# Left products in halves of their columns, and layer passes spread over all steps, in a recommendation kernel

## The chip, the cores and the metric

The kernel runs on one core of a Trainium2 chip. The metric is the device time of one execution in microseconds, the median of the runs; the times below are of three runs. A profile is one more execution, read from its hardware trace.

## The reference

```python
e = jnp.stack([tbl_0[ids[:, 0]], ..., tbl_39[ids[:, 39]]], axis=1)   # (2048, 40, 32), tables of 1000 to 125000 rows
vi, vj = e[:, I], e[:, J]                                            # all 780 pairs of fields i < j
z = jnp.einsum('bke,kef,bkf->bk', vi, W, vj)                         # W is (780, 32, 32)
h = jnp.concatenate([z, dense_ctx], axis=1)                          # (2048, 796)
h = jnp.maximum(h @ W_top1 + b_top1, 0.0)                            # 512
h = jnp.maximum(h @ W_top2 + b_top2, 0.0)                            # 256
y = h @ W_top3                                                       # 1
```

All of it is float32. For each row of the batch 40 embeddings are looked up, each pair of fields goes through a 32x32 matrix of its own, and three layers follow.

## The kernel before, in words

The batch of 2048 is cut into four tiles of 512 rows. The 40 fields are cut into ten chunks of four; chunk c's embeddings of a tile lie as a 128x512 tensor (four fields of 32 on the partitions, the rows of the batch along the free axis). Chunks 0 to 2 hold fields of small tables ("hot"), chunks 3 to 9 the others ("cold").

*Getting embeddings.* A hot chunk is looked up on TensorE: one-hot matrices are compared on VectorE (`compare` in the vector block) or, some, made by two passes of ScalarE (`compare` in the scalar block, lines 528 and 531), and are multiplied with the table in three bfloat16 pieces (`look_up`, line 672). `on_act` says which of the one-hots ScalarE makes. The sum stands in the PSUM bank `aux_ps`, which ScalarE copies to SBUF (line 555). Cold chunks are gathered by GpSimd's indirect DMAs, 16 for each chunk and tile, strictly in order, tile by tile and chunk by chunk (lines 494 and 507), into six slots of `rows`. In tile 0 TensorE turns a gathered chunk (line 729), in tiles 1 to 3 VectorE does, in 32x32 blocks (`block_turn`, line 628), which waits until the chunk has landed. Row numbers for tiles 1 to 3 are worked out by VectorE in `find_rows` (line 633), seven instructions together.

*Groups.* The pairs of a tile are done in 50 groups, 200 in all, of up to four units; a unit is 128 partitions of products. A whole unit multiplies one field of chunk m, 32 rows of the array, with the 32x128 weights of the four fields of chunk c (`transform`, line 695). In a mixed unit each of the four fields has a left field of its own, as four products of 32x32 weights (line 700). 160 groups are of four whole units; the mixed ones have four or three units. Two units share a `t_ps` slot of two banks, and there are three slots. VectorE multiplies a slot with the right-hand embeddings (`products`, line 618), and TensorE sums over the 32 dimensions with a matrix of ones (`sum_products`, line 716) into `z_ps`, two groups behind the products. Each float32 matmul runs as two passes over its columns.

*Order.* `work()` writes the order of TensorE's, VectorE's and ScalarE's work down once, in `PLAN`; each engine walks through it and does its own part. After group k of a tile stand the extra steps of that place: look-ups and turns in tile 0, block turns at `TURN_AT` and `NEXT_TURN_AT`, and in tiles 1 to 3 the layers of the tile before, at places that `LAYERS` lists. A layer's pass is four matmuls of 32 weight columns side by side, over 512 rows of the batch (`hid1`, line 737; `hid2`, line 744; `out_row`, line 759). `hid1` has four parts of seven passes, `hid2` two of four, and the output row two. All parts use the bank `aux_ps`, one after the other; ScalarE takes each with its bias and Relu (lines 563 and 567). Tile 0 has 58 of the groups (the hot groups of tiles 0, 1 and 2 among them), tiles 1 and 2 have 46, tile 3 has 50.

*Tail.* After the last group the layers of tile 3 run with full 128x128 weights (`last_hid1`, line 749, 4 parts of 7 passes; `last_hid2`, line 753), each part in a bank of `t_ps`.

Of the kernel before, what the change touches and what calls it, by code (L numbers as in the profile page):

```python
# [9 lines left out]
ALU = mybir.AluOpType  # L10
ACT = mybir.ActivationFunctionType

P = 128
# [3 lines left out]
TB = 512  # L17
# [88 lines left out]
def work():  # L106

    plan, groups = [], []

    def group(n, of):  # L110
        groups.append((n, of))
        plan.append(("t", len(groups) - 1, 0, 0))
        if len(groups) > SUMS_BEHIND:
            plan.append(("z", len(groups) - 1 - SUMS_BEHIND, 0, 0))

    plan.extend(("hot", 0, c, k) for c in range(HOT) for k in range(ROW_BLOCKS[c]))
    steps = beside_first_tile()
    for k, (n, of) in enumerate(first_tile()):
        group(n, of)
        plan.extend(steps[k])  # L120
    for n in range(1, TILES):
        steps = steps_of(n)
        for k, of in enumerate(later_tile(n)):
            group(n, of)
            plan.extend(steps[k])
    plan.extend(("z", g, 0, 0) for g in range(len(groups) - SUMS_BEHIND, len(groups)))
    return plan, groups


# [53 lines left out]


def steps_of(n):

    steps = [[] for _ in later_tile(n)]
    for c, k in TURN_AT[n].items():
        steps[k].append(("block", n, c, 0))
    if n + 1 < TILES:  # L190
        for c, k in NEXT_TURN_AT.items():
            steps[k].append(("block", n + 1, c, 0))
    for (kind, m), (first, counts) in LAYERS.items():
        done = 0
        for k, many in enumerate(counts):
            steps[first + k] += [(kind, n - 1, m, done + x) for x in range(many)]
            done += many
    return steps


PLAN, GROUPS = work()
# [2 lines left out]

def ends_job(kind, n, c, k):

    return (kind == "turn" or (kind == "hot" and k == ROW_BLOCKS[c] - 1)
            or (kind == "hid1" and k == Z_BLOCKS - 1)
            or (kind == "hid2" and k == HID1 // P - 1) or (kind == "out" and k == HID2 // P - 1))


JOBS = [(kind, n, c) for kind, n, c, k in PLAN if ends_job(kind, n, c, k)]
# [83 lines left out]
def dlrm_tower_kernel(nc, x, out):  # L296
# [3 lines left out]
    with ctx:  # L300
# [124 lines left out]
        def _(sp):  # L425
# [43 lines left out]
            sp.dma_start(w1[:, :, :], x["w1"]).then_inc(mlp_loaded, 16)  # L469
            sp.dma_start(w2[:, :, :], x["w2"]).then_inc(mlp_loaded, 16)  # L470
            for n in range(TILES):
                sp.wait_ge(aux_taken, (JOB["out", n, 0] if n < TILES - 1 else len(JOBS) + 6) + 1)
# [40 lines left out]
        def _(act):  # L513
# [60 lines left out]


            fills = len(FILLS)
            for m in range(HID1 // P):
                act.wait_ge(aux_filled, fills + m + 1)
                nc.scalar.activation(h1[:, m, :], last_bank(m), ACT.Relu, bias=b1[:, m:m + 1]).then_inc(aux_taken, 1)
            for m in range(HID2 // P):  # L580
                act.wait_ge(aux_filled, fills + HID1 // P + m + 1)
                nc.scalar.activation(h2[:, m, :], last_bank(HID1 // P + m), ACT.Relu,
                                     bias=b2[:, m:m + 1]).then_inc(aux_taken, 1)
            act.wait_ge(aux_filled, fills + HID1 // P + HID2 // P + 1)
# [4 lines left out]
        def _(dve):  # L589
# [40 lines left out]
            def find_rows():  # L630
                dve.wait_ge(cold_ids_loaded, 32)
                for c in range(COLD):
                    nc.vector.tensor_scalar(row_of[:, c, :], cold_ids[:, c, :], base[:, c:c + 1], None,
                                            ALU.add).then_inc(rows_known, 1)

            split(FIRST[0], 0, first_loaded[0])
            compare(0)
# [5 lines left out]
            for kind, n, c, k in PLAN:  # L643
                if kind == "hot":
                    j = HOT_STEP[n, c, k] + AHEAD_DVE
                    if j < len(HOT_STEPS):
                        tile, chunk, row_block = HOT_STEPS[j]
                        if tile == 0 and chunk > 0 and row_block == 0:
                            split(blocks_of(chunk), chunk + 1, raw_loaded[chunk])
                        if not ON_ACT[j]:  # L650
                            compare(j)
                elif kind == "t":
                    products(n)
                    if n == ROWS_FOUND_AT:
                        find_rows()
                elif kind == "block":
                    block_turn(n, c)

        @block.tensor
        def _(pe):  # L660
# [19 lines left out]
            def transform(g):  # L680
# [5 lines left out]
                for u, (unit, _) in enumerate(units):  # L686
# [44 lines left out]
                last.then_inc(aux_filled, 1)  # L731


            def hid1(n, m, t):
                for q in range(PER):
                    at = slice(m * P + q * DIM, m * P + (q + 1) * DIM)
                    last = nc.tensor.matmul(aux_ps[q * DIM:(q + 1) * DIM, :], w1[:, t, at], z_place(n, t),  # L737
                                            start=(t == 0), stop=(t == Z_BLOCKS - 1), tile_position=(0, q * DIM))
                return last

            def hid2(m, t):
                for q in range(PER):
                    at = slice(m * P + q * DIM, m * P + (q + 1) * DIM)
                    last = nc.tensor.matmul(aux_ps[q * DIM:(q + 1) * DIM, :], w2[:, t, at], h1[:, t, :],  # L744
                                            start=(t == 0), stop=(t == HID1 // P - 1), tile_position=(0, q * DIM))
                return last

# [13 lines left out]
                                            tile_position=(0, q * DIM))  # L761
                return last

            for kind, n, c, k in PLAN:
                if kind == "hot":
                    look_up(n, c, k)
                elif kind == "t":
                    transform(n)
                elif kind == "z":
                    sum_products(n)  # L770
                elif kind == "turn":
                    turn(n, c)
                elif kind != "block":
                    if k == 0:
                        pe.wait_ge(aux_taken, JOB[kind, n, c])
                        if kind == "hid1" and c == 0:
                            pe.wait_ge(mlp_loaded, 16 * 5)
                            pe.wait_ge(z_taken, Z_ORDER[n, Z_BLOCKS - 1] + 1)
                            pe.wait_ge(dense_loaded[n], 16)
                    last = hid1(n, c, k) if kind == "hid1" else hid2(c, k) if kind == "hid2" else out_row(k)  # L780
                    if ends_job(kind, n, c, k):
                        last.then_inc(aux_filled, 1)

            pe.wait_ge(prod_made, PAIRS_BEFORE[NG])
            pe.wait_ge(dense_loaded[TILES - 1], 16)
            for m in range(HID1 // P):
                for t in range(Z_BLOCKS):
                    if m == 0 and t == Z_BLOCKS - 1:
                        pe.wait_ge(z_taken, len(Z_ENDS))
                    last = last_hid1(m, t)  # L790
                last.then_inc(aux_filled, 1)
            for t in range(HID1 // P):
                pe.wait_ge(aux_taken, len(JOBS) + t + 1)
                for m in range(HID2 // P):
                    last = last_hid2(m, t)
                    if t == HID1 // P - 1:
                        last.then_inc(aux_filled, 1)
            for t in range(HID2 // P):
                pe.wait_ge(aux_taken, len(JOBS) + HID1 // P + t + 1)
                last = out_row(t)  # L800
            last.then_inc(aux_filled, 1)

# [14 lines left out]
```

## Time and profile before

| | us |
|---|---|
| median of three runs | 657.98 |
| the three runs | 657.37, 657.98, 659.66 |
| the profiled execution | 658.21 |
| its span, first to last instruction | 656.4 |
| TensorE busy | 633.1 |
| VectorE busy | 527.2 |
| GpSimd busy | 432.3 |
| ScalarE busy | 161.0 |

The span is shorter than the time of the execution by what lies before its first and behind its last instruction. A busy time is the union of an engine's instructions; TensorE's matmuls overlap, and one that runs beside others counts once. Mean granted clock of TensorE over the span: 0.992 of 2.4 GHz.

### The profile page before, as it was taken

To read this page: it belongs to the slowest core of one execution; us is meant where nothing else is said; L and a number is where in the kernel's file an instruction comes from. 1 tells how busy PE (TensorE), PEld (TensorE's weight loads), DVE (VectorE), ACT (ScalarE), POOL (GpSimd) and SP (SyncE) were. 2 spreads that over 40 slices of the span, in tenths; PEclk is the share of its full clock that TensorE was granted. 3 is DMA by queue.
4 is the path that set the end of the run, shared out by engine and by line. 5 is a ranking of instruction groups with operands and counts; after the bars stand their busy time and mean duration, and the time that the engine had idled before them with its cause. 6 is when DMAs were issued, how large, how long until landed. Compare 5 with 4: busy or idle time off the path is not lost.

```text
span 656.4 us, 13899 instructions
## 1 busy us (share of the span) xinstructions
PE 633.1 (96%) x6164; PEld 182.8 (28%) x6164; DVE 527.2 (80%) x513; ACT 161.0 (25%) x184; POOL 432.3 (66%) x452
## 2 busy tenths in 40 slices
PE   4679999999999999999999999999999999999998
PEld 1323333333333222222222222222222222222243
DVE  6759889999998988888889788878888888888800
ACT  2678677568560000000010000000100000000001
POOL 4777777777777777777777777777777777700000
PEclk9789999999999999999999999999999999999999
DMA  8923131201012311101111110111111110100000
GB/s 225 323 41 82 33 59 18 44 14 16 14 16 67 106 15 16 15 14 14 14 14 16 15 15 14 14 15 14 15 15 14 17 14 15 14 4 2 1 0 0
DMA packets 24204, 22.50 MB, mean 34 GB/s; under 512 B 8320, under 2 KB 22544, under 8 KB 24016
## 3 DMA queue, kind: packets, MB, share of 16 engines
q0 software_dynamic: 14336, 7.37, 8.5%
q1 hardware_dynamic: 9392, 13.76, 7.2%
q8 instruction: 48, 0.79, 0.5%
q10 hardware_dynamic: 416, 0.49, 0.5%
q14 instruction: 12, 0.10, 0.1%
HBM read 21.58 MB, written 0.01 MB: 33 GB/s over the span
## 4 chain that ended last, share of the span: by engine, by line
PE 93%; ACT 3%; DVE 2%; issue 2%; DMA 1%; ACTq 0%; DVEq 0%
PE z_ps L716 29%; PE t_ps L695 27%; PE aux_ps L737 11%; PE aux_ps L672 10%; PE t_ps L700 7%; PE t_ps L749 4%; PE aux_ps L744 3%; PE t_ps L753 1%; ACT onehot L528 1%; DVE prod L618 1%; DMA numbers_raw<-in_hot 1%; ACT onehot L531 1%; PE aux_ps L729 1%; PE aux_ps L759 0%; DVE onehot L604 0%
## 5 line engine op out<-in xcount | busy, mean ns | idle before, releaser
L507 POOL DMA_INDIRECT rows<-in_tables,row_of x336 | 318.6, 948 | 102.4 <-issue 102.1
L618 DVE TENSOR_TENSOR prod<-t_ps,et_odd 128x1024 f32<-128x1024 f32 x180 | 207.5, 1201 | 40.1 <-PE t_ps L695 37.9
L618 DVE TENSOR_TENSOR prod<-t_ps,et_even 128x1024 f32<-128x1024 f32 x180 | 207.5, 1198 | 31.3 <-PE t_ps L695 27.7
L716 PE MATMUL z_ps<-prod,pick_sb 128*32 128x512 f32 x1560 | 212.9, 605 | 0.0
L494 POOL DMA_INDIRECT rows<-in_tbl,ids_all x112 | 113.4, 1013 | 41.2 <-issue 33.8
L695 PE MATMUL t_ps<-et_hot,w 32*128 32x512 f32 x704 | 103.7, 640 | 0.7 <-ACT et_even L558 0.7
L716 PEld LDWEIGHTS z_ps<-prod,pick_sb 128*32 128x32 f32 x1560 | 31.6, 108 | 154.6 <-DVE prod L618 105.9
L528 ACT ACTIVATE onehot<-ids,numbers_raw 128x1024 bf16<-128x1024 int16 x54 | 61.5, 1139 | 26.6 <-PE aux_ps L672 25.1
L672 PE MATMUL aux_ps<-onehot,numbers_raw 128*32 128x512 bf16 x392 | 46.1, 403 | 15.1 <-DVE onehot L604 8.4
L531 ACT ACTIVATE onehot<-onehot 128x1024 bf16<-128x1024 bf16 x54 | 57.1, 1057 | 1.7
L604 DVE TENSOR_SCALAR onehot<-ids,numbers_raw 128x2048 bf16<-128x2048 int16 (+1 forms) x77 | 53.1, 727 | 4.0 <-PE aux_ps L672 4.0
L737 PE MATMUL aux_ps<-z_even,w 128*32 128x512 f32 x384 | 54.2, 593 | 0.0
L618 DVE TENSOR_TENSOR prod<-t_ps,et_hot 128x1024 f32<-128x1024 f32 (+1 forms) x40 | 42.7, 1112 | 11.8 <-PE t_ps L700 9.5
L535 ACT ACTIVATE z_odd<-z_ps 128x512 f32<-128x512 f32 x12 | 7.2, 597 | 165.1 <-PE z_ps L716 165.1
L695 PEld LDWEIGHTS t_ps<-et_hot,w 32*128 32x128 f32 x704 | 29.5, 183 | 63.6 <-DVE prod L618 35.7
L672 PE MATMUL aux_ps<-onehot,rest 128*32 128x512 bf16 x392 | 46.2, 404 | 0.0
L672 PE MATMUL aux_ps<-onehot,low 128*32 128x512 bf16 x392 | 45.9, 401 | 0.0
L695 PE MATMUL t_ps<-et_even,w 32*128 32x512 f32 x288 | 45.4, 640 | 0.2 <-DVE prod L618 0.2
L695 PE MATMUL t_ps<-et_odd,w 32*128 32x512 f32 x288 | 44.4, 640 | 0.0
L535 ACT ACTIVATE z_even<-z_ps 128x512 f32<-128x512 f32 x12 | 7.2, 597 | 123.4 <-PE z_ps L716 123.4
L737 PE MATMUL aux_ps<-z_odd,w 128*32 128x512 f32 x192 | 27.5, 593 | 0.0
L744 PE MATMUL aux_ps<-h,w 128*32 128x512 f32 x192 | 25.0, 592 | 0.0
(45 smaller groups left out, 300.0 us busy)
## 6 DMA issues: line engine op xcount, KB each, us to landing
ids<-in_hot_ids SPq DMA_DIRECT2D x12, 512.0 KB, 6.4
rows<-in_tables,row_of POOLq DMA_INDIRECT x336, 2.4
rows<-in_tbl,ids_all POOLq DMA_INDIRECT x112, 2.4
w<-in_w SPq DMA_DIRECT2D x1, 1792.0 KB, 7.4
w<-in_pairs SPq DMA_DIRECT2D x2, 576.0 KB, 10.5
w<-in_pairs SPq DMA_DIRECT2D x2, 448.0 KB, 8.5
numbers_raw<-in_hot SPq DMA_DIRECT2D x1, 640.0 KB, 9.5
w<-in_pairs SPq DMA_DIRECT2D x2, 320.0 KB, 7.2
```

Of the source, the lines that this page charges most:

```text
L494: nc.gpsimd.indirect_dma_start(rows[:, q % ROW_SLOTS, b, s * DIM:(s + 1) * DIM], None, x[f"tbl_{field}"], bass.IndirectOffsetOnAxis(ap=ids ...
L507: nc.gpsimd.indirect_dma_start(rows[:, q % ROW_SLOTS, b, first:first + DIM], None, x["tables"], bass.IndirectOffsetOnAxis(ap=row_of[:, c - ...
L528: nc.scalar.activation(to, ids16[:, u % IDS_SLOTS, fields, :], ACT.Abs, bias=minus_row_number[:, k:k + 1]).then_inc(distance_made, 1)
L531: nc.scalar.activation(to, to, ACT.Relu, bias=1.0, scale=-1.0).then_inc(onehot_made_act, 1)
L604: nc.vector.tensor_scalar(onehot[:, j % ONEHOT_SLOTS, first:PER, :], ids16[:, u % IDS_SLOTS, first:PER, :], row_number[:, k:k + 1], None, ...
L618: nc.vector.tensor_tensor(prod[:, g % PROD_SLOTS, 2 * half:2 * half + size, :], ps[:, 0:size, :], et(n, right).unsqueeze(1).to_broadcast([ ...
L672: last = nc.tensor.matmul(aux_ps[s * DIM:(s + 1) * DIM, :], piece[part][:, BLOCKS_BEFORE[c] + k, s, :], onehot[:, j % ONEHOT_SLOTS, s, :], ...
L695: last = nc.tensor.matmul(to, w[rows_a, W_AT[right, m], :], et(n, m)[rows_a, :], start=True, stop=True, tile_position=(a * DIM, 0))
L700: last = nc.tensor.matmul(to[rows_s, :], w[rows_a, W_AT[right, right], rows_s], et(n, m)[rows_a, :], start=True, stop=True, tile_position= ...
L716: last = nc.tensor.matmul(z_ps[col * DIM:(col + 1) * DIM, :], pick[:, slot, :], prod[:, g % PROD_SLOTS, u, :], start=(g == column[0]), sto ...
L737: last = nc.tensor.matmul(aux_ps[q * DIM:(q + 1) * DIM, :], w1[:, t, at], z_place(n, t), start=(t == 0), stop=(t == Z_BLOCKS - 1), tile_po ...
L744: last = nc.tensor.matmul(aux_ps[q * DIM:(q + 1) * DIM, :], w2[:, t, at], h1[:, t, :], start=(t == 0), stop=(t == HID1 // P - 1), tile_pos ...
```

## The change

- A whole unit's product with 32x128 weights becomes two with 32x64 weights, side by side in the array.
- `LAYERS` and `steps_of` go. `beside_later_tiles` hands out one step of layer work for each of the 142 groups of tiles 1 to 3, in one stream through the tiles. After three whole passes the next inner pass is split into two halves of the batch, each in a step of its own. The output row's two sums come in one step. The stream ends with six of the seven passes of the first part of `hid1` of tile 3, beside the last groups; the seventh runs in the tail, between passes of the second part.
- `on_act` no longer names one-hots of chunks 1 and 2 of tile 0 and of chunk 0 of tile 1: those five are compared by VectorE.
- `find_rows` does one chunk after each of the groups 8 to 14, in place of all seven after group 24.
- Waits: the first part of `hid1` waits for each block of z before the pass that reads it, not for the last block before its first pass.

```diff
-ROWS_FOUND_AT = 24
+ROWS_FOUND_FROM = 8
...
-    few = {(0, 1): (3,), (0, 2): (1, 5), (1, 0): (1, 5), (1, 1): (2, 6), (1, 2): (2, 6)}
+    few = {(1, 1): (2, 6), (1, 2): (2, 6)}
...
-LAYERS = {("hid1", 0): (3, (1,) * 7), ("hid1", 1): (11, (1,) * 7), ("hid1", 2): (19, (1,) * 7),
-          ("hid1", 3): (27, (1,) * 7), ("hid2", 0): (35, (1,) * 4), ("hid2", 1): (39, (1,) * 4),
-          ("out", 0): (44, (1, 1))}
...
+WHOLE_PASSES = 3
...
+def passes():
+    for n in range(TILES):
+        for kind, parts, sums in (("hid1", HID1 // P, Z_BLOCKS), ("hid2", HID2 // P, HID1 // P)):
+            for m in range(parts):
+                for t in range(sums):
+                    if n == TILES - 1 and t == Z_BLOCKS - 1:
+                        return
+                    yield kind, n, m, t, 0 < t < sums - 1
+        yield "out", n, 0, 0, False
...
+def spread_passes():
+    whole = 0
+    for kind, n, m, t, can_split in passes():
+        if kind == "out":
+            yield [(kind, n, m, (x, None)) for x in range(HID2 // P)]
+        elif whole >= WHOLE_PASSES and can_split:
+            yield [(kind, n, m, (t, 0))]
+            yield [(kind, n, m, (t, 1))]
+            whole = 0
+        else:
+            yield [(kind, n, m, (t, None))]
+            whole += 1
...
+def beside_later_tiles():
+    layers = spread_passes()
+    for n in range(1, TILES):
+        turns = {k: (n, c) for c, k in TURN_AT[n].items()}
+        if n + 1 < TILES:
+            turns |= {k: (n + 1, c) for c, k in NEXT_TURN_AT.items()}
+        for k, _ in enumerate(later_tile(n)):
+            yield next(layers, []) + ([("block", *turns[k], 0)] if k in turns else [])
...
-                        last = nc.tensor.matmul(to, w[rows_a, W_AT[right, m], :], et(n, m)[rows_a, :],
-                                                start=True, stop=True, tile_position=(a * DIM, 0))
+                        for half in range(2):
+                            cols = slice(half * P // 2, (half + 1) * P // 2)
+                            last = nc.tensor.matmul(to[cols, :], w[rows_a, W_AT[right, m], cols], et(n, m)[rows_a, :],
+                                                    start=True, stop=True, tile_position=(a * DIM, half * P // 2))
...
+                    last = nc.tensor.matmul(aux_ps[q * DIM:(q + 1) * DIM, rows_b], w1[:, t, at],
+                                            z_place(n, t)[:, rows_b], start=(t == 0), stop=(t == Z_BLOCKS - 1),
+                                            tile_position=(0, q * DIM))
...
+                if kind == "hid1" and m == 0 and half != 1:
+                    if n == 0 and t == 0:
+                        pe.wait_ge(mlp_loaded, 16 * 5)
+                    if t == 0:
+                        pe.wait_ge(dense_loaded[n], 16)
+                    pe.wait_ge(z_taken, Z_ORDER[n, t] + 1)
...
-            for m in range(HID1 // P):
+            for t in range(Z_BLOCKS - 1):
+                last_hid1(1, t)
+            layer("hid1", TILES - 1, 0, Z_BLOCKS - 1, None)
+            last_hid1(1, Z_BLOCKS - 1).then_inc(aux_filled, 1)
+            for m in range(2, HID1 // P):
```

## Rows read from the trace of the kernel before

**Rows 1.** Windows (stretch, length, busy us by engine, clock, DMA): start, tiles 2, 3.

```profile
8.40:37.40 29.00, 22.32 (x294) 10.26 (x294) 23.22 (x32) 19.31 (x20) 22.65 (x21) 0.88 0.95 268
351.00:480.60 129.60, 129.60 (x1196) 32.63 (x1192) 109.17 (x100) 7.99 (x13) 97.91 (x105) 1.00 0.10 14
480.60:621.70 141.10, 141.10 (x1312) 35.84 (x1308) 118.92 (x108) 8.75 (x15) 72.36 (x77) 1.00 0.08 11
```

**Rows 2.** Timeline (start us, length us, engine), TensorE, steps with a pass.

```profile
306.33 1.14 PE L695 MATMUL t_ps<-et_hot,w 32*128 32x512 f32 x8
307.40 1.07 PE L716 MATMUL z_ps<-prod,pick_sb 128*32 128x512 f32 x8
308.29 1.04 PE L737 MATMUL aux_ps<-z_even,w 128*32 128x512 f32 x8
309.26 0.71 PE L695 MATMUL t_ps<-et_odd,w 32*128 32x512 f32 x4
```

**Rows 3.** Timeline, VectorE beside the last groups of tile 3.

```profile
609.67 11.02 DVE L618 TENSOR_TENSOR prod<-t_ps,et_odd 128x1024 f32<-128x1024 f32 x10 [0.21 <-PE t_ps L695]
```

**Rows 4.** GpSimd's gathers of tiles 1 to 3; their landing; one of tile 0.

```profile
L507 POOL DMA_INDIRECT rows<-in_tables,row_of x336: 940/944/1327, 155.4 to 575.2; - x168
...
DMA to landing us min/median/max: 2.2/2.4/3.3
...
30.64 0.94 POOL L494 DMA_INDIRECT rows<-in_tbl,ids_all  x1 [0.30 <-issue]
```

**Rows 5.** Timeline of GpSimd and VectorE around chunk 7 of tile 2.

```profile
395.36 0.95 POOL L507 DMA_INDIRECT rows<-in_tables,row_of  x1 [0.30 <-issue]
...
402.29 0.70 DVE L628 STREAM_TRANSPOSE et_even<-rows 128x512 f32<-128x512 f32 x1
```

**Rows 6.** Timeline around chunk 4 of tile 3.

```profile
475.30 0.94 POOL L507 DMA_INDIRECT rows<-in_tables,row_of  x1 [0.30 <-issue]
...
478.05 0.40 PE L759 MATMUL aux_ps<-h,w 128*1 128x128 f32 x8
478.38 1.11 PE L700 MATMUL t_ps<-et_even,w 32*32 32x512 f32 x24
...
481.76 0.70 DVE L628 STREAM_TRANSPOSE et_odd<-rows 128x512 f32<-128x512 f32 x1
482.38 4.60 DVE L618 TENSOR_TENSOR prod<-t_ps,et_odd 128x1024 f32<-128x1024 f32 x4
...
484.68 1.06 PE L716 MATMUL z_ps<-prod,pick_sb 128*32 128x512 f32 x6
485.67 0.65 PE L700 MATMUL t_ps<-et_hot,w 32*32 32x512 f32 x7
```

**Rows 7.** Matmul records (min/median/max ns), and timeline of a mixed group.

```profile
L695 PE MATMUL t_ps<-et_hot,w x8: 587/640/692, 306.3 to 306.9; 32*128 32x512 f32 x8
...
L700 PE MATMUL t_ps<-et_odd,w x32: 587/598/612, 254.5 to 255.1; 32*32 32x512 f32 x32
...
254.52 1.16 PE L700 MATMUL t_ps<-et_odd,w 32*32 32x512 f32 x32
255.61 1.07 PE L716 MATMUL z_ps<-prod,pick_sb 128*32 128x512 f32 x8
```

**Rows 8.** The start: a page group, the chain's wait, ScalarE's copy.

```profile
L672 PE MATMUL aux_ps<-onehot,numbers_raw 128*32 128x512 bf16 x392 | 46.1, 403 | 15.1 <-DVE onehot L604 8.4 <-issue 3.6 <-ACT et_hot L555 3.1
...
38.58 3.72 issue
...
41.61 0.58 ACT L555 ACTIVATE et_hot<-aux_ps 128x512 f32<-128x512 f32 x1
```

**Rows 9.** Group of VectorE's compares (count, busy us, mean ns).

```profile
L604 DVE TENSOR_SCALAR onehot<-ids,numbers_raw 128x2048 bf16<-128x2048 int16 (+1 forms) x77 | 53.1, 727 | 4.0 <-PE aux_ps L672 4.0
```

**Rows 10.** Timeline of TensorE, start and end of the tail's first layer.

```profile
621.74 1.13 PE L749 MATMUL t_ps<-z_hot,w 128*128 128x512 f32 x2
...
645.88 7.03 PE L753 MATMUL t_ps<-h,w 128*128 128x512 f32 x16
```

More of the change, by code:

```diff
@@ L120, in work @@
         plan.extend(steps[k])
+    steps = beside_later_tiles()
     for n in range(1, TILES):
-        steps = steps_of(n)
-        for k, of in enumerate(later_tile(n)):
+        for of in later_tile(n):
             group(n, of)
-            plan.extend(steps[k])
+            plan.extend(next(steps))
     plan.extend(("z", g, 0, 0) for g in range(len(groups) - SUMS_BEHIND, len(groups)))
+    plan.append(("hid1", TILES - 1, 0, (Z_BLOCKS - 1, None)))
     return plan, groups
@@ L179 @@
 NEXT_TURN_AT = {3: 41, 4: 45}
-LAYERS = {("hid1", 0): (3, (1,) * 7), ("hid1", 1): (11, (1,) * 7), ("hid1", 2): (19, (1,) * 7),
-          ("hid1", 3): (27, (1,) * 7), ("hid2", 0): (35, (1,) * 4), ("hid2", 1): (39, (1,) * 4),
-          ("out", 0): (44, (1, 1))}
[L185 to L198, printed above, removed]
+WHOLE_PASSES = 3
[28 more added lines that the diff above has]
+            yield next(layers, []) + ([("block", *turns[k], 0)] if k in turns else [])
 PLAN, GROUPS = work()
@@ L205, in ends_job @@
 def ends_job(kind, n, c, k):
-    return (kind == "turn" or (kind == "hot" and k == ROW_BLOCKS[c] - 1)
-            or (kind == "hid1" and k == Z_BLOCKS - 1)
-            or (kind == "hid2" and k == HID1 // P - 1) or (kind == "out" and k == HID2 // P - 1))
+    if kind == "hot":
+        return k == ROW_BLOCKS[c] - 1
+    sums = {"hid1": Z_BLOCKS, "hid2": HID1 // P, "out": HID2 // P}
+    return kind == "turn" or (kind in sums and k in ((sums[kind] - 1, None), (sums[kind] - 1, 1)))
 JOBS = [(kind, n, c) for kind, n, c, k in PLAN if ends_job(kind, n, c, k)]
@@ L471, in _ @@
             for n in range(TILES):
-                sp.wait_ge(aux_taken, (JOB["out", n, 0] if n < TILES - 1 else len(JOBS) + 6) + 1)
+                sp.wait_ge(aux_taken, (JOB["out", n, 0] if n < TILES - 1 else len(JOBS) + 5) + 1)
                 sp.dma_start(out_v[n], y[0:P:DIM, :]).then_inc(y_stored, 16)
@@ L628, in block_turn, with find_rows @@
                 nc.vector.transpose(et(n, c), rows[:, q % ROW_SLOTS].rearrange("p b d -> p (b d)")).then_inc(turned, 1)
[L630 to L634, printed above, removed]
+            def find_rows(c):
+                if c == 0:
+                    dve.wait_ge(cold_ids_loaded, 32)
+                nc.vector.tensor_scalar(row_of[:, c, :], cold_ids[:, c, :], base[:, c:c + 1], None,
+                                        ALU.add).then_inc(rows_known, 1)
             split(FIRST[0], 0, first_loaded[0])
@@ L653, in _ @@
                     products(n)
-                    if n == ROWS_FOUND_AT:
-                        find_rows()
+                    if ROWS_FOUND_FROM <= n < ROWS_FOUND_FROM + COLD:
+                        find_rows(n - ROWS_FOUND_FROM)
                 elif kind == "block":
@@ L731, in turn, with batch_rows, hid1, hid2 @@
                 last.then_inc(aux_filled, 1)
[L734 removed]
+            def batch_rows(half):
+                return slice(0, TB) if half is None else slice(half * TB // 2, (half + 1) * TB // 2)
+            def hid1(n, m, t, half):
+                rows_b = batch_rows(half)
                 for q in range(PER):
                     at = slice(m * P + q * DIM, m * P + (q + 1) * DIM)
[L737 to L741 removed]
+                    last = nc.tensor.matmul(aux_ps[q * DIM:(q + 1) * DIM, rows_b], w1[:, t, at],
+                                            z_place(n, t)[:, rows_b], start=(t == 0), stop=(t == Z_BLOCKS - 1),
+                                            tile_position=(0, q * DIM))
+                return last
+            def hid2(m, t, half):
+                rows_b = batch_rows(half)
                 for q in range(PER):
                     at = slice(m * P + q * DIM, m * P + (q + 1) * DIM)
[L744 removed]
+                    last = nc.tensor.matmul(aux_ps[q * DIM:(q + 1) * DIM, rows_b], w2[:, t, at], h1[:, t, rows_b],
                                             start=(t == 0), stop=(t == HID1 // P - 1), tile_position=(0, q * DIM))
@@ L762, in out_row, with layer @@
                 return last
-            for kind, n, c, k in PLAN:
+            def layer(kind, n, m, t, half):
+                if t == 0 and half != 1:
+                    pe.wait_ge(aux_taken, JOB[kind, n, m])
+                if kind == "hid1" and m == 0 and half != 1:
[4 more added lines that the diff above has]
+                    pe.wait_ge(z_taken, Z_ORDER[n, t] + 1)
+                if kind == "hid1":
+                    last = hid1(n, m, t, half)
+                elif kind == "hid2":
+                    last = hid2(m, t, half)
+                else:
+                    last = out_row(t)
+                if ends_job(kind, n, m, (t, half)):
+                    last.then_inc(aux_filled, 1)
+            for kind, n, c, k in PLAN[:-1]:
                 if kind == "hot":
@@ L773, in _ @@
                 elif kind != "block":
[L774 to L782, printed above, removed]
-            pe.wait_ge(prod_made, PAIRS_BEFORE[NG])
-            pe.wait_ge(dense_loaded[TILES - 1], 16)
-            for m in range(HID1 // P):
+                    layer(kind, n, c, *k)
+            pe.wait_ge(prod_made, PAIRS_BEFORE[NG])
+            for t in range(Z_BLOCKS - 1):
[3 more added lines that the diff above has]
+            for m in range(2, HID1 // P):
                 for t in range(Z_BLOCKS):
-                    if m == 0 and t == Z_BLOCKS - 1:
-                        pe.wait_ge(z_taken, len(Z_ENDS))
                     last = last_hid1(m, t)
```

14 lines of the change are left out of this document (8 added, 6 removed).

## The prediction

> **What bounds the kernel now.** I read the page's chain of waits first; it lies on TensorE almost throughout. Then windows by tile: in tiles 2 and 3 TensorE is busy throughout, VectorE for 84%, GpSimd for 76 and 51% [rows 1]. A busy TensorE can still be held by somebody, so I went down to one step in the timeline. A step with a layer pass has three parts: the left products of a group take 1.07 us, the sum over a group two behind 0.89, the pass 0.97, together 2.92 [rows 2]. A step without a pass would last some 2.07 us, and there VectorE is the slower: beside the last groups, which have none, its ten products follow without a gap, 11.02 us with one of half size: 2.32 for a group of two [rows 3]. So TensorE sets the pace where there is a pass, VectorE where there is none.
>
> Then GpSimd, which is off the chain. Its 336 gathers for tiles 1 to 3 follow one another to the last, issued at 575.2 [rows 4]; between two issues 64 apart, at 395.36 and 475.30, they are 1.249 us apart [rows 5, 6], with 0.944 of work and no other engine named in the gap. This is a clock of its own: making the other engines faster does not move it. VectorE's block transposes consume it, and in two places little room is left. For chunk 7 of tile 2 the last gather is issued at 395.36, lands 2.4 later [rows 4] at 397.8, and the transpose starts at 402.29: 4.5 us [rows 5]. For chunk 4 of tile 3 it is 475.30 + 2.4 = 477.7 against 481.76: 4.1 us [rows 6]. VectorE waits in order, so a transpose that finds its chunk missing holds all products behind it, and TensorE, with three product slots (a group and a half), stops soon after.
>
> **The left products.** A matmul record's length at the first and the second pass is 692 and 587 ns with 128 weight columns, 612 and 587 with 32 [rows 7]. The first pass after a change of shape thus pays for its weight load: 105 ns for 128 columns, 25 for 32, so about 53 for 64. Against that stand four more products. A mixed group's 16 products take 254.52 to 255.61 = 1.09 us [rows 7], a whole group's four 1.07; with 0.08 less for the load, twelve more products cost 0.10, 8 ns each. So a whole group costs 1.07 - 0.053 + 4 x 0.008 = 1.05: 0.02 less, for 160 groups. The bounds: nothing for the starts and the load of 32 columns, -0.08; the starts and no gain in the load, +0.03. I take -0.02, since 64 columns lie between the two kinds shown. The change of shape itself (0.97 - 0.86 = 0.11 us between a pass and the next products) stays.
>
> One rule of the Trainium skill speaks against this edit. TensorE: Matmul & The Clock Gate, section "Wait — 56ns, not 53.3ns?", says that starts of matmuls never come closer than about 25 ns. By it the four more products would cost 100 ns, and a group 0.047 more instead of 0.02 less. The row of 16 products in 1.09 us does not bear it out.
>
> **The passes.** Before, 108 of the 142 steps hold a whole pass, 6 half of an output row, 28 nothing. After, I count 89 whole passes, 25 split ones (50 steps) and 3 output rows: one thing for each step. A half pass saves half of 0.86: 2.92 - 0.02 - 0.43 = 2.47 us, just over VectorE's 2.32. An output row costs as much (478.05 to 478.38 less the change of shape, 0.22, for each of its two sums [rows 6]). Whole steps cost 2.90.
> - Tile 2: 29 x 2.90 + 17 x 2.47 = 126.1 against 129.6 [rows 1]: 3.5 less. Tile 1 has the same counts and lacks as many passes before; I take 3.5 there too.
> - The last bank's hand-over now comes in adjacent steps: ScalarE has 1.05 + 0.89 of TensorE's next group to take it, and its longest operation there is under 0.7. I cost it at nothing; uncovered it would be up to 0.7 us at five places in each tile.
> - The earlier waits for blocks of z come at least four steps after the block's last sum: nothing. Behind them on TensorE all else is queued.
> - Where a transpose (0.70 [rows 6]) falls on half steps, VectorE has 3.0 for 2.47: up to 0.5 us at some three places in each tile, most of it in the slack of whole steps; nothing.
>
> **The start.** ScalarE makes its one-hots in order ahead of the copy that frees the accumulation bank. TensorE stands for 3.1 and 3.6 us before look-ups and for 3.7 before a turn, and in the last of these ScalarE's copy starts only at 41.61, end to end behind one-hots [rows 8]. The granted clock is low for a while there (mean 0.88 of the full level, between 1.2 and 2.4 GHz [rows 1]). Without the one-hots the copies come at once. The work goes to VectorE, 5 x 0.73 = 3.7 us [rows 9], whose compares are then next late. The gain is at least 10.4 - 3 x 0.6 (the copies) - 1.3 (ScalarE's table load, which then waits for the first copy's turn) - 3.7 = 3.6, at most 10.4 - 1.8 = 8.6 and some 3 us of slow clock more. I take 8. The lump of row numbers merely moves, long before GpSimd asks for them at 155.4.
>
> **What is late next.** Up to the end of tile 2 the gains are 8 + 44 x 0.02 (tile 0) + 3.5 + 3.5 = 15.9 us. The gathers allow 4.5 at chunk 7 of tile 2 and 4.1 at chunk 4 of tile 3. So VectorE will wait there for GpSimd, and all beyond 4.1 us is given back. The sum must start from the landing, not from the start of the kernel:
> - Transpose of chunk 4 of tile 3 at 477.7. The first product behind it starts 0.62 later and takes some 1.2 (four that overlap take 4.60): 479.5. Then the rest of the next group's left products until its sum, 484.68 - 483.58 = 1.1, less 0.02; the sum, 0.88; the half pass with the change of shape, 0.54. The mixed group that starts at 485.67 [rows 6] starts at 482.0: 3.7 us earlier. TensorE had work ahead, hence not 4.1.
> - From there 24 whole steps x 2.90, 7 of mixed groups x 2.92, 17 with a half pass or the output row x 2.47 = 132.0, and two sums more, 0.88 + 0.86 + 0.11: the tail starts at 615.85 instead of 621.74, 5.9 earlier.
> - Tail: 28 passes took 645.88 - 621.74 = 24.14 [rows 10], 0.862 each. Six leave the tail: 5.17. The seventh is done in four column pieces: two changes of shape and two loads, 0.35 back. Net 4.8.
> - Five more compares slow the gathers. From 30.64 to 155.4 [rows 4] 96 gathers are 1.30 us apart, later 1.249: 4.9 us, beside some 45 of VectorE's 77 compares (the others lie before or after), 0.1 each: 0.5 us later. The bounds are 0 and 5 x 0.73, a compare that holds GpSimd for its whole length.
>
> Sum: 656.4 - 5.9 - 4.8 + 0.5 = 646.2 us of span. The profiled execution took 658.21, 1.8 more than its span, and lies 0.23 above the median of 657.98: 647.8, which I round to **648 us**.
>
> The last upper bound is also a rule of the Trainium skill, SBUF — State Buffer, section "Who interferes with whom": a VectorE operation in a two-port mode holds the port pair that it shares with GpSimd for the whole instruction. By it the sum would be 3.2 us more, 651. The rows show 0.1 us a compare on the mean, far less.
>
> **Rivals.**
> - *The gathers don't bind*, because the gains before tile 3 stay under 4.1 us (the start loses what tiles 1 and 2 win). Then the time is 658 - (0 to 4.1) - 2.3 (tile 3) - 4.8 = 647 to 651, and up to 656.5 if the tile's steps win nothing either. Against it: the start would have to lose 4 us, while ScalarE's hold on it is plain. 0.12, of it 0.01 within 2 us of no change.
> - *The gathers come earlier and don't bind*: all gains count, 8 + 0.9 + 3.5 + 3.5 + 2.3 + 4.8 = 23, so 635. It needs the gap of 0.305 us or the 1.30 of tile 0 to shrink; the change touches neither. 0.06.
> - *The four more starts outweigh the load*: at the bound above a group is 0.05 longer than I took, and 38 such groups lie behind the last binding transpose: 650. Against it, the 16 products in 1.09 us. 0.04. The rule of 25 ns named above would make it 0.067 a group and 650.5.
> - *The two column halves don't run side by side*, and the change is slower: each group takes two more passes of 0.43, 160 x 0.86 = 137 us, 658 + 137 - 20 (the other gains) = 775. From 20 / 160 = 0.12 us a group on it is slower than before. Against it: the mixed groups run 16 products, four on each group of rows, in the time of four. 0.07.
> - *A half pass costs as much as a whole one*, since its four weight loads are the same. Then the 50 half steps gain nothing: 23 - 50 x 0.43 = 1.5, so 656.5. Against it: a sum of the output row, a quarter of the columns, takes a quarter [rows 6]. 0.07, of it 0.03 (half passes somewhat cheaper) faster by over 2 us.
>
> **How the numbers follow.** The forecast has 0.64. Its own range: -2.3 to +2 for the products behind the transpose, -0.5 to +3.2 for the gathers, +1.7 if TensorE idles long enough there for the clock to fall as at the start, 0.4 for the tail: 645 to 652. With the rivals' nearer ends, 643 to 654 leaves out 0.06 below and 0.14 above. Two timings of this kernel tell apart about 0.3%, 2 us. Faster by more: 0.64 + 0.11 + 0.06 + 0.04 + 0.03 = 0.88; within: 0.01 + 0.04 = 0.05; slower: 0.07.
>
> **What would show it.** In the changed trace a whole group's products should take 1.05 us; steps be 2.90 and 2.47; the last gather be issued near 576; VectorE should wait for gathers before transposes late in tile 2 (TensorE's clock may fall there, which the next wait absorbs) and before that of chunk 4 of tile 3; the tail should hold 21 full passes and start near 616. The prediction is wrong if no transpose of tile 3 waits, if the gathers end before 570, or if a whole group takes over 1.1 us.

## The result, and the profile after

| | before | changed |
|---|---|---|
| median, us (four runs each) | 658.01 | 648.22 |
| lowest to highest, us | 657.37 to 659.66 | 647.97 to 650.32 |
| the profiled execution, us | 658.21 | 647.97 |
| its span, us | 656.4 | 646.1 |

The ratio of the times is 0.985, with a 95% interval of 0.983 to 0.9871. The predicted time was 648.0, the predicted span 646.2.

First the page of the changed kernel, its chain of waits by engine, and then the steps of that chain around the last binding transpose (start us, length us, what).

```profile
POOL 55%; PE 25%; issue 17%; DMA 1%; DVE 0%; ACT 0%; ACTq 0%; POOLq 0%
```

```profile
473.94 0.95 POOL rows L531
474.88 0.30 issue
475.19 2.35 DMA rows<-in_tables,row_of
477.54 0.02 issue
477.56 0.07 DVE et_odd L653
477.63 0.57 issue
478.20 1.20 DVE prod L643
479.40 0.04 issue
479.44 1.09 PE t_ps L723 x8
...
481.95 1.09 PE t_ps L728 x32
```

Before, the chain lay on TensorE almost throughout; now GpSimd's gathers carry it from 7.59 to 475.19, and TensorE only what follows. The last gather of chunk 4 of tile 3 is issued at 475.19, lands 2.35 later, and VectorE transposes at once: there is no slack left where [rows 6] had 4.1 us. Behind it stand the terms that the prediction wrote down: 0.6 to the first product, 1.2 for it, 1.1 for the left products, then 1.42 for a sum and a half pass (480.53 to 481.95).

VectorE's own rows show all the waits for gathers (start us, length us, idle time before it and what ended it; the last two lines are sums over the kernel: us in total, times, longest):

```profile
378.33 0.71 DVE L653 STREAM_TRANSPOSE et_even<-rows 128x512 f32<-128x512 f32 x1 [3.42 <-DMA rows<-in_tables,row_of]
397.71 0.71 DVE L653 STREAM_TRANSPOSE et_even<-rows 128x512 f32<-128x512 f32 x1 [2.81 <-DMA rows<-in_tables,row_of]
477.56 0.71 DVE L653 STREAM_TRANSPOSE et_odd<-rows 128x512 f32<-128x512 f32 x1 [1.58 <-DMA rows<-in_tables,row_of]
...
DVE et_even L653 <- DMA rows<-in_tables,row_of: 7.8, 3, 3.4
DVE et_odd L653 <- DMA rows<-in_tables,row_of: 1.6, 1, 1.6
```

Chunk 7 of tile 2, transposed at 402.29 in [rows 5], is transposed at 397.71, 2.45 behind the issue of its last gather (395.26). There are four waits, 9.4 us together (the fourth, 1.62, is at 339.14); before there was none.

Windows of tiles 2 and 3, and of two waits within them (stretch, length, busy us of PE, PEld, DVE, ACT, POOL, granted clock, DMA share, GB/s):

```profile
337.30:475.70 138.40, 134.21 (x1572) 31.43 (x1568) 109.88 (x100) 7.99 (x13) 104.57 (x112) 0.96 0.10 15
475.70:616.30 140.60, 140.45 (x1737) 33.76 (x1733) 118.63 (x107) 8.58 (x14) 75.96 (x81) 1.00 0.07 12
376.00:388.00 12.00, 9.65 (x74) 1.99 (x66) 6.09 (x7) 0.00 (x0) 8.96 (x11) 0.72 0.09 14
476.00:490.00 14.00, 13.85 (x178) 3.20 (x166) 10.41 (x10) 0.60 (x1) 10.52 (x12) 1.00 0.09 14
```

TensorE, busy for all of tile 2 in [rows 1], now stands for 4.2 us there, and its granted clock falls: 0.72 of the full level on the mean after the longest wait, between 1.2 and 2.4 GHz. Behind 475.7 it is busy throughout again, at the full level.

A whole step and two half steps (timeline, TensorE), which answer to [rows 2]:

```profile
232.77 1.11 PE L723 MATMUL t_ps<-et_hot,w 32*64 32x512 f32 x16
233.81 1.06 PE L744 MATMUL z_ps<-prod,pick_sb 128*32 128x512 f32 x8
234.70 1.04 PE L769 MATMUL aux_ps<-z_hot,w 128*32 128x512 f32 x8
235.67 1.11 PE L723 MATMUL t_ps<-et_hot,w 32*64 32x512 f32 x16
...
237.59 0.61 PE L769 MATMUL aux_ps<-z_even,w 128*32 128x256 f32 x8
238.14 1.15 PE L723 MATMUL t_ps<-et_hot,w 32*64 32x512 f32 x16
```

The group's products take 232.77 to 233.81 = 1.04 us instead of 1.07, the whole step 2.90, the half step that follows 238.14 - 235.67 = 2.47. The lengths of single products (min/median/max ns) give the load: 638 at a first pass, 587 at a second, so 51 ns for 64 columns between the 105 and 25 of [rows 7].

```profile
L723 PE MATMUL t_ps<-et_hot,w x21: 587/638/639, 232.8 to 235.7; 32*64 32x512 f32 x21
```

The start (timeline, TensorE), which answers to [rows 8]:

```profile
17.11 0.40 PE L697 MATMUL aux_ps<-onehot,numbers_raw 128*32 128x512 bf16 x4 [2.27 <-DVE onehot L629]
25.34 0.40 PE L697 MATMUL aux_ps<-onehot,numbers_raw 128*32 128x512 bf16 x4 [1.18 <-DVE onehot L629]
31.95 1.14 PE L728 MATMUL t_ps<-et_hot,w 32*32 32x512 f32 x32
33.96 0.63 PE L757 MATMUL aux_ps<-ident_sb,rows 128*128 128x128 f32 x4 [0.87 <-DMA rows<-in_tbl,ids_all]
```

The waits for ScalarE (3.1, 3.6 and 3.7 us) have gone; what is late now is VectorE's compares, as foreseen, with 3.5 us, and the first group starts at 31.95 instead of 37.44.

The tail (timeline, TensorE), which answers to [rows 10]:

```profile
616.29 1.12 PE L783 MATMUL t_ps<-z_hot,w 128*128 128x512 f32 x2
621.64 1.06 PE L769 MATMUL aux_ps<-z_odd,w 128*32 128x512 f32 x8
635.61 7.03 PE L787 MATMUL t_ps<-h,w 128*128 128x512 f32 x16
```

It starts at 616.29 (621.74 before), with the one pass in column pieces at 621.64, and `last_hid2` starts at 635.61.

### The profile page after: what moved, and what is told of

The parts are those of the page before. It is cut to its first block, busy times and chain, and to the rows that moved or that the text cites. A ratio compares the mean times of both kernels' runs of the same rounds, so it can differ in the third digit from the quotient of the medians.

```text
span 646.1 us, 16918 instructions
## 1 busy us (share of the span) xinstructions
PE 625.0 (97%) x7686; PEld 169.8 (26%) x7686; DVE 530.4 (82%) x518; ACT 140.1 (22%) x164; POOL 432.4 (67%) x452
## 4 chain that ended last, share of the span: by engine, by line
POOL 55%; PE 25%; issue 17%; DMA 1%; DVE 0%; ACT 0%; ACTq 0%; POOLq 0%
POOL rows L531 37%; POOL rows L518 18%; PE z_ps L744 8%; PE t_ps L723 6%; PE aux_ps L769 4%; PE t_ps L783 3%; PE t_ps L728 2%; PE aux_ps L778 1%; PE t_ps L787 1%; DMA ids_all<-in_ids 1%; DMA rows<-in_tables,row_of 0%; DVE prod L643 0%; PE aux_ps L793 0%; ACT h L607 0%; ACTq L540 0%
## 5 line engine op out<-in xcount | busy, mean ns | idle before, releaser
L643 DVE TENSOR_TENSOR prod<-t_ps,et_odd 128x1024 f32<-128x1024 f32 x180 | 208.5, 1201 | 33.7 <-PE t_ps L723 26.5
L723 PE MATMUL t_ps<-et_hot,w 32*64 32x512 f32 x1408 | 103.9, 621 | 3.2 <-DVE et_even L653 2.4
L769 PE MATMUL aux_ps<-z_even,w 128*32 128x512 f32 (+1 forms) x480 | 58.5, 507 | 0.0
L697 PE MATMUL aux_ps<-onehot,numbers_raw 128*32 128x512 bf16 x392 | 45.3, 394 | 11.4 <-DVE onehot L629 11.4
L552 ACT ACTIVATE onehot<-ids,numbers_raw 128x1024 bf16<-128x1024 int16 x44 | 50.1, 1139 | 19.6 <-PE aux_ps L697 18.2
L555 ACT ACTIVATE onehot<-onehot 128x1024 bf16<-128x1024 bf16 x44 | 46.5, 1057 | 1.4
L723 PE MATMUL t_ps<-et_even,w 32*64 32x512 f32 x576 | 43.9, 617 | 1.8 <-DVE prod L643 1.8
L587 ACT ACTIVATE h<-aux_ps,b 128x512 f32<-128x512 f32 x13 | 8.9, 688 | 162.0 <-PE aux_ps L769 162.0
L723 PE MATMUL t_ps<-et_odd,w 32*64 32x512 f32 x576 | 40.7, 613 | 0.0
L723 PEld LDWEIGHTS t_ps<-et_hot,w 32*64 32x64 f32 x1408 | 22.0, 131 | 58.6 <-DVE prod L643 30.8
L769 PE MATMUL aux_ps<-z_odd,w 128*32 128x512 f32 (+1 forms) x296 | 36.4, 522 | 0.0
L778 PE MATMUL aux_ps<-h,w 128*32 128x512 f32 (+1 forms) x240 | 27.0, 507 | 0.0
```

The lines of the kernel that those rows point to most:

```text
L552: nc.scalar.activation(to, ids16[:, u % IDS_SLOTS, fields, :], ACT.Abs, bias=minus_row_number[:, k:k + 1]).then_inc(distance_made, 1)
L555: nc.scalar.activation(to, to, ACT.Relu, bias=1.0, scale=-1.0).then_inc(onehot_made_act, 1)
L643: nc.vector.tensor_tensor(prod[:, g % PROD_SLOTS, 2 * half:2 * half + size, :], ps[:, 0:size, :], et(n, right).unsqueeze(1).to_broadcast([ ...
L697: last = nc.tensor.matmul(aux_ps[s * DIM:(s + 1) * DIM, :], piece[part][:, BLOCKS_BEFORE[c] + k, s, :], onehot[:, j % ONEHOT_SLOTS, s, :], ...
L723: last = nc.tensor.matmul(to[cols, :], w[rows_a, W_AT[right, m], cols], et(n, m)[rows_a, :], start=True, stop=True, tile_position=(a * DIM ...
L769: last = nc.tensor.matmul(aux_ps[q * DIM:(q + 1) * DIM, rows_b], w1[:, t, at], z_place(n, t)[:, rows_b], start=(t == 0), stop=(t == Z_BLOC ...
```

## The experiments

Each ratio is to the kernel before on the same chip; the changed kernel ran again beside e6 to e8.

**e5, the changed kernel again.** No edit.

> The changed kernel itself, as the base of the runs beside it. Both theories: 0.985 of the kernel before, some 648 us.

Measured 648.55 us, ratio 0.9849 (0.983 to 0.9868): the first result over again. Its profile is of another execution, and there the chain leaves the gathers already at chunk 7 of tile 2; at chunk 4 of tile 3 VectorE waits only 0.26 us (chain, then VectorE's timeline):

```profile
395.32 2.27 DMA rows<-in_tables,row_of
...
477.60 0.71 DVE L653 STREAM_TRANSPOSE et_odd<-rows 128x512 f32<-128x512 f32 x1 [0.26 <-DMA rows<-in_tables,row_of]
```

Behind chunk 7 the granted clock was lower than in the first profile (0.72 of the full level on the mean from 396 to 408, against 0.86), tile 3 began at 477.12 instead of 475.73, and the span is 646.4 instead of 646.1. The two places that the prediction named lie so near to each other that either can be the last that binds.

**e3, half of the gathers of tiles 1 to 3.** The slots keep older rows for the rest, so the embeddings of these tiles are partly others; all work of the other engines stays.

```diff
+        def gathers_to(q):
+            return sum(GATHERS if x < COLD else GATHERS // 2 for x in range(q % ROW_SLOTS, q + 1, ROW_SLOTS))
...
-                    for j in range(BLOCKS):
+                    for j in range(0, BLOCKS, 2):
...
-                dve.wait_ge(gathered[q % ROW_SLOTS], GATHERS * (q // ROW_SLOTS + 1))
+                dve.wait_ge(gathered[q % ROW_SLOTS], gathers_to(q))
```

> The changed kernel, but of the 16 gathers of a chunk in tiles 1 to 3 only every second one is done; the other rows of the slot keep what was there, so part of the gathering is left out. Theory: no transpose waits, and all the gains come through: 658 - 23 = 635 (633 to 638). Rival (the gathers do not set the end): 648.

Measured 636.1 us, ratio 0.9674 (0.9653 to 0.9696), granted clock 1.0 over the span. No transpose waits for a gather; the group of gathers (busy us, mean ns, idle before and what ended it) shows GpSimd waiting for VectorE instead:

```profile
L534 POOL DMA_INDIRECT rows<-in_tables,row_of x168 | 160.1, 953 | 149.6 <-DVE et_even L656 59.5 <-issue 47.5 <-DVE et_odd L656 42.6
```

So the waits for gathers, with the clock that falls behind them, hold the changed kernel 0.985 - 0.9674 = 0.0176 or 11.6 us above what its other engines do without these waits. The traces put it into tile 2, 126.8 us long instead of 138.4, while tile 1 starts at 209.68 instead of 209.48. That fewer gathers make VectorE faster is no rival: its products last as long as in the changed kernel, 1201 ns on the mean in both (window of tile 2 and VectorE's group in e3, then the same group in the changed kernel):

```profile
337.50:464.30 126.80, 126.80 (x1572) 30.42 (x1568) 110.08 (x100) 7.98 (x13) 52.82 (x57) 1.00 0.05 9
L646 DVE TENSOR_TENSOR prod<-t_ps,et_odd 128x1024 f32<-128x1024 f32 x180 | 208.6, 1201 | 34.2 <-PE t_ps L726 27.8 <-PE t_ps L731 4.4
...
L643 DVE TENSOR_TENSOR prod<-t_ps,et_odd 128x1024 f32<-128x1024 f32 x180 | 208.5, 1201 | 33.7 <-PE t_ps L723 26.5
```

The three runs that follow take parts of the change out of this kernel, where what a part saves shows in full.

**e6, half of the gathers and the early one-hots back on ScalarE.** e3's edit, and:

```diff
-    few = {(1, 1): (2, 6), (1, 2): (2, 6)}
+    few = {(0, 1): (3,), (0, 2): (1, 5), (1, 0): (1, 5), (1, 1): (2, 6), (1, 2): (2, 6)}
```

> Half of the gathers of tiles 1 to 3 left out, and the five early one-hots on ScalarE again. Theory (the start's gain is real and is given back to the gathers only where they bind): 636.1 us of the run with half of the gathers plus some 10.7, by which the transpose of tile 1's first chunk came later when the one-hots were put back: 647 (645.5 to 648). Rival (the start was never worth more than the 1 to 2 us by which the run with the one-hots back was longer): 637 to 638.

Measured 644.68 us, ratio 0.9778 (0.9758 to 0.9799): 0.0104 above e3, 6.8 us, give or take some 2 by the two intervals. The two profiled executions lie further apart, 643.3 - 633.6 = 9.7 us of span, and 9.6 of it is there when tile 1 starts (219.27 against 209.68). The start does hold its gain; by the ratios it is less than this run's expectation, and the prediction's 8 lies between the two figures.

**e7, half of the gathers and products of 128 columns.** e3's edit, and:

```diff
-                        for half in range(2):
-                            cols = slice(half * P // 2, (half + 1) * P // 2)
-                            last = nc.tensor.matmul(to[cols, :], w[rows_a, W_AT[right, m], cols], et(n, m)[rows_a, :],
-                                                    start=True, stop=True, tile_position=(a * DIM, half * P // 2))
+                        last = nc.tensor.matmul(to, w[rows_a, W_AT[right, m], :], et(n, m)[rows_a, :],
+                                                start=True, stop=True, tile_position=(a * DIM, 0))
```

> Half of the gathers of tiles 1 to 3 left out, and whole units as one product of 128 columns again. Theory (a group is 0.025 to 0.03 us shorter with two products of 64 columns, wherever TensorE sets the pace): 636.1 + 160 x 0.026 = 640.2 (639 to 641). Rival (the narrow products are worth 0.07 us a group, as the 2.7 us over 38 groups behind the last binding wait would have it): 647.

Measured 641.07 us, ratio 0.9732 (0.9712 to 0.9752): 0.0058 above e3, 3.8 us, give or take some 2 again, or 0.024 for each of 160 groups. The prediction had 0.02.

**e8, half of the gathers and no half passes.** e3's edit, and for a pass in two halves a whole one and a step with nothing:

```diff
-            yield [(kind, n, m, (t, 0))]
-            yield [(kind, n, m, (t, 1))]
+            yield [(kind, n, m, (t, None))]
+            yield []
```

> Half of the gathers of tiles 1 to 3 left out, and in place of the two halves of a split pass a whole pass and an empty step. Theory (an empty step lasts 2.04 us, but the next one waits for VectorE's product, and the two take 2.04 + 3.4 instead of 2.47 + 2.51): 25 x 0.45 = 11 us more, 647 (645 to 649). Rival (the three product slots smooth an empty step away): 636 to 638.

Measured 645.34 us, ratio 0.9795 (0.9776 to 0.9813): 0.0121 above e3, 8.0 us, give or take some 2, or 0.32 for each of 25 pairs. So a half pass is cheaper than a whole one, and spreading two halves pays. By the prediction's numbers a whole step and an empty one that VectorE paces, 2.90 + 2.32, against 2 x 2.47, is 0.28 a pair. The trace shows more, and why (TensorE's timeline): the empty step takes 2.04, and the whole step behind it 3.35, since its products wait for VectorE. Against 2.47 + 2.51 for two half steps that is 0.41 more.

```profile
222.99 1.11 PE L726 MATMUL t_ps<-et_hot,w 32*64 32x512 f32 x16
225.03 1.58 PE L726 MATMUL t_ps<-et_hot,w 32*64 32x512 f32 x16
228.38 0.69 PE L726 MATMUL t_ps<-et_hot,w 32*64 32x512 f32 x8
```

**e1, the changed kernel with the early one-hots back.** The edit of e6 alone.

> The changed kernel with the five early one-hots given back to ScalarE. Theory (GpSimd's gathers set the time of VectorE's transposes in tiles 2 and 3, and what was won before is given back there): the first products start 5 to 6 us later, tile 1 some 10 us later, the waits for gathers in tile 2 shrink or vanish, that of chunk 4 of tile 3 stays; time 648.2, within 1 us of the changed kernel. Rival (the gains of the parts add up): 648.2 + 9 to 11 = 657 to 659.

Measured 649.48 us, ratio 0.9871 (0.9848 to 0.9895): 0.0021 above the changed kernel, some 1.4 us, within what the two intervals can't tell apart. Of the gain of the start only that much shows where the gathers bind: in the profile tile 1 starts 10.7 us later than in the changed kernel (220.14), tile 3 no later (475.05 against 475.73). What is lost lies behind that. VectorE's transpose of chunk 4 of tile 3 now has only 0.2 us of other waits ahead of it instead of 7.8, waits longer, and TensorE's clock falls behind it (timeline, then the window):

```profile
478.16 0.71 DVE L653 STREAM_TRANSPOSE et_odd<-rows 128x512 f32<-128x512 f32 x1 [2.37 <-DMA rows<-in_tables,row_of]
480.04 1.09 PE L723 MATMUL t_ps<-et_hot,w 32*64 32x512 f32 x8 [1.25 <-DVE prod L643]
...
476.00:490.00 14.00, 12.74 (x148) 2.97 (x141) 9.22 (x9) 0.60 (x1) 10.65 (x12) 0.88 0.08 14
```

The transpose starts 0.6 later than in the changed kernel, with its last gather issued 0.7 later (475.89), and the tail 2.25 later (618.54): the other 1.65 lie behind the transpose, where the clock falls.

**e2, the changed kernel with products of 128 columns.** The edit of e7 alone.

> The changed kernel with whole units as one product of 128 weight columns again. Theory (gathers bind): only the 38 groups behind the last binding transpose count, 38 x 0.025 to 0.03 = 1.0 to 1.2 us; time 649.3. Rival (gains add up): 160 groups, 4 to 5 us; time 652.2 to 653.

Measured 650.61 us, ratio 0.9891 (0.9871 to 0.9911): 0.0041 above, 2.7 us, between the two expectations. VectorE's waits for gathers (us in total, times, longest) are still there, 7.2 us in place of 9.4, and the chain leaves the gathers at the longest of them, before chunk 7 of tile 2 (last line):

```profile
DVE et_even L653 <- DMA rows<-in_tables,row_of: 6.0, 2, 5.4
DVE et_odd L653 <- DMA rows<-in_tables,row_of: 1.2, 1, 1.2
...
395.89 2.33 DMA rows<-in_tables,row_of
```

Behind that place stand 62 groups of whole units, not 38: at 0.024 each, 1.5 us. Its last gather is issued 0.6 later than in the changed kernel (395.26), whose cause stays open. Together that is 2.1 of the 2.7 us by which the tail starts later in the profile (619.01 against 616.29).

**e9, the spread passes alone:** the changed kernel with the edits of e6 and e7 together (without half of the gathers).

> Of the change only the layers' spreading, halves, the passes beside the last groups and the earlier row numbers: products of 128 columns and the early one-hots as before. Theory (the gathers give back what the start and the products win before tile 3): gains before tile 3 about 3 us, under the 4.1 that the gathers allow, so no or hardly a wait; then 1 in tile 3 and 4.9 in the tail: 658 - 9 = 649, about 1 us from the whole change. Rival (each part adds what it wins): 648.4 + 8 + 4 = 660.

Measured 650.53 us, ratio 0.9894 (0.9871 to 0.9917), with one wait left: even this kernel meets the gathers.

```profile
478.45 0.71 DVE L653 STREAM_TRANSPOSE et_odd<-rows 128x512 f32<-128x512 f32 x1 [1.29 <-DMA rows<-in_tables,row_of]
```

The passes and the tail alone bring 0.0106 of the whole 0.015, 7.0 of 9.9 us; the products and the start together add 0.0044, 2.9 us, give or take some 2, though e6 and e7 show that they save 10.6. In the profile the tail starts 2.0 us later than in the changed kernel (618.32): 0.9 by the later transpose, and 0.9 by 38 groups at 0.024. The expectation had 9 us for this kernel and hardly a wait; it gained 7.0.

**e4, the transposes later.** The changed kernel with each late transpose nearer to the group that needs it; chunk 4 of the next tile is turned in its own tile.

```diff
-FIRST_BLOCK_TURN_AT = {52: (1, 3), 56: (1, 4)}
+FIRST_BLOCK_TURN_AT = {52: (1, 3)}
...
-TURN_AT = {n: {5: 6, 6: 12, 7: 17, 8: 25, 9: 33} if n < TILES - 1 else {5: 9, 6: 15, 7: 22, 8: 29, 9: 37}
+TURN_AT = {n: {4: 2, 5: 6, 6: 12, 7: 18, 8: 26, 9: 34} if n < TILES - 1 else {4: 2, 5: 10, 6: 16, 7: 22, 8: 30, 9: 38}
            for n in range(1, TILES)}
-NEXT_TURN_AT = {3: 41, 4: 45}
+NEXT_TURN_AT = {3: 42}
```

> The changed kernel with VectorE's transposes at later steps: chunk 4 at step 2 of its own tile in place of step 45 of the tile before, most others one step later, each two steps before the first group that needs it. Theory: each transpose may start later by 2.9 us or more without harm, the gathers bind less: chunk 7 of tile 2 then allows 4.5 + 2.9 = 7.4 us of gain instead of 4.1 at chunk 4 of tile 3, and chunk 7 of tile 3 allows 9; time 643 (641 to 645). Rival (the waits for gathers are a symptom, the steps set the time): 648, or slower, since transposes closer to their use hold TensorE.

Measured 644.33 us, ratio 0.98 (0.978 to 0.982): 0.005 or 3.3 us below the changed kernel, and faster than both kernels. The waits for gathers fall from 9.4 to 6.3 us. Chunk 4 of tile 3 waits no more; the last wait, 0.4, is before chunk 7 of tile 3, and the chain leaves the gathers at chunk 7 of tile 2 (395.29), where this run's expectation put the bound:

```profile
DVE et_even L653 <- DMA rows<-in_tables,row_of: 5.9, 3, 3.5
DVE et_odd L653 <- DMA rows<-in_tables,row_of: 0.4, 1, 0.4
```

**e10, the kernel before with the transposes later.** The edit of e4 on the kernel before.

> The kernel before with nothing but the later places of the transposes. Theory (there no transpose waits for a gather, so a later place buys nothing): 658, within 0.3% of the kernel before. Rival (the places help for another reason, such as less work on VectorE beside the first groups of a tile): 654, as the later places took 4 us off the changed kernel.

Measured 657.82 us, ratio 1.0001 (0.9984 to 1.0018). Later transposes are worth nothing by themselves: they help only where the gathers bind.

## Why the prediction was right, point by point

- **The gathers bind late in tile 2 and at chunk 4 of tile 3.** Shown: the transpose that was to wait until 477.7 waited until 477.56, the mixed group behind it started at 481.88 (482.0), the tail at 616.29 (615.85). e3 shows that it is the gathers: with half of them 11.6 us come free. In e5's profile of the same kernel the other place that the prediction named, chunk 7 of tile 2, is the last on the chain, and the span differs by 0.3. Two more transposes waited than the prediction had named, at 339.14 and 378.33 in tile 2; since a later one binds, they changed nothing in its sum. The prediction's gains without that bound were 23 us; e3 measured 1 - 0.9674 = 0.0326, 21.4 us.
- **The products.** 0.02 us a group predicted; 0.03 in the timeline, 0.024 in e7. The column halves run side by side, so the rival that ended slower falls, and with it that of the starts. The rule of 25 ns between starts (the Trainium skill, TensorE: Matmul & The Clock Gate, "Wait — 56ns, not 53.3ns?") would have made the group longer; the traces show eight products with their two passes in 1.04 us, shorter than four. The figures of that section are of back-to-back matmuls, and these lie side by side in the array: the first passes of all eight start between 232.77 and 232.82.
- **The passes.** Steps of 2.90 and 2.47 as predicted (2.51 for the second of two half steps), so the rival of a half pass as dear as a whole one falls, by e8 too. Tile 1 took 209.48 to 337.31, 127.8 us, against 130.1 before: 2.3 won, not 3.5. What is missing stands in two steps: 3.74 us at 209.48, at the transpose with which the tile begins, behind steps without a pass, and 3.29 at 328.60, behind two half steps on which a transpose falls (327.15). Over 2.90 that is 0.84 + 0.39 = 1.2. The second is the cost that the prediction named and put at nothing. Here it did not reach the sum, since all gains ahead of the gathers' bound were to be given back anyway. Behind the bound it stands once more, and there it did: a transpose at 560.51 falls on half steps, and the step behind them takes 3.25, 0.35 too long (TensorE's timeline).

```profile
561.97 1.46 PE L728 MATMUL t_ps<-et_odd,w 32*32 32x512 f32 x24
...
565.22 1.11 PE L723 MATMUL t_ps<-et_hot,w 32*64 32x512 f32 x16
```

- **The start.** The prediction's 8 lies within what e6 leaves open (6.8 by the ratios, some 2 either way; 9.7 in the profiles). In the changed kernel tile 1 starts 220.92 - 209.48 = 11.4 us earlier, and e1 shows 10.7 of it to be the one-hots, the clock of the start included. ScalarE's table load, which the prediction's lower bound took off with 1.3, stands at 1.69, long before the first copy at 14.88, and nothing waits for it. Nearly all of the gain is given back: e1 is only some 1.4 us slower.
- **The clock.** It fell in tile 2, as foreseen, and the next wait absorbed it (in e5's profile only just: 0.26 us of that wait were left). Behind chunk 4 of tile 3 it did not fall in the changed kernel, and did in e1. The range held 1.7 us for this; e1's loss of some 1.4 is no more than that.
- **The gathers' delay** was mis-sized: 0.5 later predicted, the last issued 0.1 us earlier than in [rows 4], though VectorE makes 82 compares instead of 77. The first was issued earlier too, at 7.59 instead of 7.84, so from first to last it is 0.16 us longer.

```profile
L531 POOL DMA_INDIRECT rows<-in_tables,row_of x336: 940/944/1380, 155.2 to 575.1; - x168
```

  By the rule on shared ports (the Trainium skill, SBUF — State Buffer, "Who interferes with whom") five more compares could have cost their whole length, an estimated 5 x 0.73 = 3.7 us; this trace shows no such delay.
- **The tail.** 4.8 less predicted; from its first pass to the span's end it is 646.1 - 616.3 = 29.8 now and 34.7 before, 4.9 less.

The rest of the sum, 0.1 us of span between 646.2 and 646.1, is two misses that cancel: the tail started 0.44 later than predicted, 0.35 of it by the step at 561.97, and the 0.5 for the gathers did not come. That the sum came out so close is in that part luck.

## What to carry to other kernels

Look for an engine off the path that runs at a pace of its own, and work out, at each place where its results are consumed, how much earlier the consumer can come before it waits: gains ahead of the last such place count up to that slack and no further, gains behind it count in full. Where two such places have nearly the same slack, as here (4.5 and 4.1 us), reckon with either as the last. Then put the waits for it as late as the consumers allow; that earned 3.3 us here, and nothing in the kernel where the pace did not bind.

## What the hardware did that was not expected

- One wait of VectorE for a gather costs more than itself. After the wait of 3.42 us TensorE stood for 2.35 us, and the granted clock was 0.72 of the full level on the mean over 12 us. The next group's products took 3.10 us instead of 1.11, in part because their second half waited for VectorE's first product; the sum behind them, which waited for nobody, took 1.94 instead of 1.06. In e1, a stand of 1.25 us was followed by a mean of 0.88 over 14 us.

```profile
376.13 0.61 PE L769 MATMUL aux_ps<-z_odd,w 128*32 128x256 f32 x8
379.10 3.10 PE L723 MATMUL t_ps<-et_hot,w 32*64 32x512 f32 x16 [2.35 <-DVE et_even L653]
382.12 1.94 PE L744 MATMUL z_ps<-prod,pick_sb 128*32 128x512 f32 x8
383.83 1.08 PE L769 MATMUL aux_ps<-z_odd,w 128*32 128x256 f32 x8
```

- Splitting a 128-column product of 32 rows in two saves half of the load that a change of shape exposes, 51 ns instead of 105, and the four more starts take back only half of that: eight products take 1.04 us instead of 1.07 for four.
